# Every engine's loops written out as straight code in a six-part Perceiver kernel

### What is the reference?

```python
x = x + _L0_xattn_ref(_layernorm(x), ctx_4096, ...)   # fake-quantised matmul with the context
x = x + _L0_attn_ref(_layernorm(x), ...)               # 32 heads, 8 key heads, 4-bit weights, RoPE, causal
x = x + _L0_ffn_ref(_layernorm(x), ...)                # sign weights, routed scales
x = x + _L1_xattn_ref(_layernorm(x), ctx_4096, mask, Wq, Wk, Wv, Wo, ...)
x = x + _L1_attn_ref(_layernorm(x), Wq, Wk, Wv, Wo)    # 32 heads of 16
x = x + _L1_ffn_ref(_layernorm(x), ...)                # gate, up, down, 4-bit weights
...
    # _L1_xattn_ref, for each of 16 batches: 32 queries, 512 context rows, 32 heads of 128
    q = (hidden_states @ Wq.T).reshape(bsz, q_len, H, HD).transpose(0, 2, 1, 3)
    k = (cross_attention_states @ Wk.T).reshape(bsz, kv_len, KVH, HD).transpose(0, 2, 1, 3)
    v = (cross_attention_states @ Wv.T).reshape(bsz, kv_len, KVH, HD).transpose(0, 2, 1, 3)
    q = _rmsnorm(q, q_norm_w)
    k = _rmsnorm(jnp.repeat(k, GROUPS, axis=1), k_norm_w)
    scores = jnp.einsum('bhqd,bhkd->bhqk', q, k) * scale + attention_mask[:, :, :, :kv_len]
    probs = jax.nn.softmax(scores, axis=-1)
    out = jnp.einsum('bhqk,bhkd->bhqd', probs, v)
    return out.transpose(0, 2, 1, 3).reshape(bsz, q_len, H * HD) @ Wo.T
```

### What was edited?

Each `Fori` loop in the programs of SyncE, TensorE, VectorE, ScalarE and GpSimd becomes a Python `for`, which runs when the program is built: all passes stand one after the other as instructions, with no backward branch. The pass number is then a Python integer, so each wait compares with a constant and each place is fixed. The order of operations on each engine, the buffers, the transfers and the semaphores stay the same. The diff, cut to one loop of each kind:

```diff
@@ SyncE
-            with sp.Fori(1, NKV) as g:
+            for g in range(1, NKV):
                 for u in range(NU):
                     load_block(u, g, False)
...
@@ blocks(engine, step): TensorE, VectorE, ScalarE and GpSimd
-            with engine.Fori(0, loops) as i:
+            for i in range(0, loops):
                 for j in range(6):
                     step(i * 6 + 8 + j, i + 1, 2 + j, kinds[j % 3], i * 2 + 3 + j // 3 - (j % 3 == 2))
...
@@ TensorE
-            with pe.Fori(2, NKV) as g:
+            for g in range(2, NKV):
                 group(g)
...
-            with pe.Fori(1, NH // NO - 1) as ho:
+            for ho in range(1, NH // NO - 1):
                 for r in range(NO):
                     oproj(ho * NO + r, r)
...
-            with pe.Fori(1, NH // NQ) as hq:
+            for hq in range(1, NH // NQ):
                 for r in range(NQ):
                     qstep(hq * NQ + r, r, True, True)
...
-            with pe.Fori(0, B // 2 - 1) as bp:
+            for bp in range(0, B // 2 - 1):
                 for i in range(2):
                     batch(bp * 2 + (1 + i), 1 - i, True)
...
-            with pe.Fori(NH // 2 // NO, NH // NO - 1) as ho:
+            for ho in range(NH // 2 // NO, NH // NO - 1):
                 for r in range(NO):
                     oproj4(ho * NO + r, r, False)
...
@@ VectorE
-            with ve.Fori(2, NKV - 1) as g:
+            for g in range(2, NKV - 1):
                 group(g, False)
...
-            with ve.Fori(1, B) as b:
+            for b in range(1, B):
                 batch(b, True, True)
...
@@ ScalarE
-            with act.Fori(2, NKV - 1) as g:
+            for g in range(2, NKV - 1):
                 group(g, False)
...
-            with act.Fori(1, B // 2 - 1) as bp:
+            for bp in range(1, B // 2 - 1):
                 for i in range(2):
                     batch(bp * 2 + i, i, True, True, True)
...
@@ GpSimd
-            with pool.Fori(0, NKV - 1) as g:
+            for g in range(0, NKV - 1):
                 group(g, False)
...
-            with pool.Fori(3, NH // NQ) as hq:
+            for hq in range(3, NH // NQ):
                 for r in range(NQ):
                     qstep(hq * NQ + r, r, True, True)
```

More of the change, by code:

```diff
@@ L362, in load_step @@
                         load_kv(r // 2, W, ho * 2 + r // 2 - first, ho * 2 + r // 2 - 1)
-            with sp.Fori(1, NKV // 2) as ho:
+            for ho in range(1, NKV // 2):
                 load_step(ho, "Wk", 0)
-            with sp.Fori(NKV // 2, NKV) as ho:
+            for ho in range(NKV // 2, NKV):
                 load_step(ho, "Wv", NKV)
@@ L392, in _ @@
             sp.dma_start(ctxf[:].rearrange("p c n -> p (c n)").rearrange("p (o n) -> p o n", o=1), A["ctxT"][bass.ds(0, 1)].rearrange("b p n -> p b n")).then_inc(c_loaded, 16)
-            with sp.Fori(1, NH // NQ) as hq:
+            for hq in range(1, NH // NQ):
                 for r in range(NQ):
@@ L437, in _ @@
                 sp.dma_start(dst, A[n]).then_inc(s["f_loaded"], 16)
-            with sp.Fori(2, NH // NO) as ho:
+            for ho in range(2, NH // NO):
                 for r in range(NO):
@@ L454, in _ @@
                 load_g(m, m)
-            with sp.Fori(1, NG // 6) as i:
+            for i in range(1, NG // 6):
                 for q in range(6):
@@ L1184, in _ @@
                 kv_low(a, wkl, wkh, a, 0)
-            with ve.Fori(1, NKV // 2) as ho:
+            for ho in range(1, NKV // 2):
                 ow_step(ho, wkl, wkh, 0)
-            with ve.Fori(NKV // 2, NKV) as ho:
+            for ho in range(NKV // 2, NKV):
                 ow_step(ho, wvl, wvh, NKV)
@@ L1266, in _ @@
                 qstep(n, n, True, n > 0)
-            with ve.Fori(1, NH // NQ - 1) as hq:
+            for hq in range(1, NH // NQ - 1):
                 for r in range(NQ):
@@ L1370, in _ @@
             out_low4(last, B - 1, 1)
-            with ve.Fori(2, NH // NO - 1) as ho:
+            for ho in range(2, NH // NO - 1):
                 for r in range(NO):
@@ L1689, in _ @@
                 kv_split(a, 0, wkh, 0)
-            with act.Fori(1, NKV // 2) as ho:
+            for ho in range(1, NKV // 2):
                 ow_step(ho, wkh, 0, False)
-            with act.Fori(NKV // 2, NKV) as ho:
+            for ho in range(NKV // 2, NKV):
                 ow_step(ho, wvh, NKV, False)
@@ L1760, in _ @@
                 qstep(NQ + c, c, True, True, True)
-            with act.Fori(2, NH // NQ - 1) as hq:
+            for hq in range(2, NH // NQ - 1):
                 for r in range(NQ):
@@ L1856, in _ @@
             out_high4(last, B - 1, 1)
-            with act.Fori(2, NH // NO - 1) as ho:
+            for ho in range(2, NH // NO - 1):
                 for r in range(NO):
```

### What does the profiler show before the change?

How to read it: one execution, slowest core, us unless ns; L and a number is a source line. 1 busy time by engine, 2 the same in 40 slices (tenths; PEclk the granted TensorE clock), 3 DMA queues, 4 the chain that set the end, 5 groups by cost and what they waited for, 6 DMA issues and landing times.

```text
span 1792.4 us, 31062 instructions
## 1 busy us (share of the span) xinstructions
PE 1555.0 (87%) x10841; PEld 756.6 (42%) x10841; DVE 1155.3 (64%) x2025; ACT 976.9 (55%) x1745; POOL 551.8 (31%) x393
## 2 busy tenths in 40 slices
PE   3578777897999999999999999999999969745897
PEld 1235444343343444444444444444444434433332
DVE  6989998666764554555555555455455522787797
ACT  3567675343995564564646646466465522273343
POOL 0267774001874221221212212122221100352232
PEclk9898888997999999999999999999999989866999
DMA  6734342761221221332213222132221243200241
GB/s 213 280 106 130 117 130 70 234 208 54 76 87 37 59 50 47 71 70 50 48 49 71 65 55 48 49 71 60 61 48 36 48 140 111 62 1 10 79 115 59
DMA packets 194365, 151.16 MB, mean 84 GB/s; under 512 B 143133, under 2 KB 147357, under 8 KB 191821
## 3 DMA queue, kind: packets, MB, share of 16 engines
q1 hardware_dynamic: 193724, 148.48, 30.3%
q10 hardware_dynamic: 528, 1.05, 0.2%
HBM read 114.89 MB, written 1.05 MB: 65 GB/s over the span
## 4 chain that ended last, share of the span: by engine, by line
PE 65%; DVE 12%; issue 10%; POOL 7%; DMA 3%; ACT 2%; SPq 0%; POOLq 0%; DVEq 0%; ACTq 0%
PE bank L522 19%; PE bank L523 19%; PE bank L524 19%; PE bank L766 5%; POOL area L1994 2%; DMA area<-in_ctx 2%; POOL Ql L2017 1%; POOL Ql L2077 1%; PE bank L751 1%; DVE area L1071 1%; DVE Ql L1114 1%; DVE area L1078 1%; PE bank L506 1%; POOL area L1977 1%; POOL area L1988 1%
## 5 line engine op out<-in xcount | busy, mean ns | idle before, releaser
L522 PE MATMUL bank<-area 128*128 128x512 f16 (+3 forms) x1792 | 496.4, 310 | 25.8 <-issue 17.0
L524 PE MATMUL bank<-area 128*128 128x512 f16 (+3 forms) x1792 | 497.4, 309 | 0.0
L523 PE MATMUL bank<-area 128*128 128x512 f16 (+3 forms) x1792 | 497.2, 309 | 0.0
L2043 POOL TENSOR_TENSOR area<-area 128x512 f16<-128x512 f32 x128 | 148.1, 1157 | 640.7 <-ACT area L1779 640.7
L522 PEld LDWEIGHTS bank<-area 128*128 128x128 f16 (+1 forms) x1792 | 164.9, 98 | 184.7 <-issue 69.0
L1278 DVE SCALAR_TENSOR_TENSOR area<-bank,area 128x512 f16<-128x512 f32 x128 | 88.6, 692 | 207.1 <-ACT area L1780 207.1
L524 PEld LDWEIGHTS bank<-area 128*128 128x128 f16 (+1 forms) x1792 | 165.0, 98 | 123.8 <-issue 5.4
L523 PEld LDWEIGHTS bank<-area 128*128 128x128 f16 (+1 forms) x1792 | 165.2, 98 | 112.6 <-issue 4.1
L1281 DVE SCALAR_TENSOR_TENSOR area<-bank,area 128x512 f16<-128x512 f32 x128 | 88.4, 691 | 185.5 <-ACT area L1784 185.5
L1784 ACT ACTIVATE area<-bank 128x512 f16<-128x512 f32 x128 | 76.4, 597 | 235.5 <-PE bank L524 234.8
L1778 ACT ACTIVATE area<-bank 128x512 f16<-128x512 f32 x128 | 79.8, 623 | 142.1 <-PE bank L524 142.1
(11 more groups left out here) (246 smaller groups left out, 3025.3 us busy)
## 6 DMA issues: line engine op xcount, KB each, us to landing
area<-in_ctx SPq DMA_DIRECT2D x16, 1024.0 KB, 9.0
xn<-in_ctxT SPq DMA_DIRECT2D x16, 1024.0 KB, 5.0
Qh<-in_g_q SPq DMA_DIRECT2D x33, 256.0 KB, 2.6
area<-in_qw_q SPq DMA_DIRECT2D x32, 256.0 KB, 2.7
area<-in_scales_q SPq DMA_DIRECT2D x32, 256.0 KB, 3.4
area<-in_qw_o SPq DMA_DIRECT2D x32, 256.0 KB, 4.1
area<-in_scales_o SPq DMA_DIRECT2D x32, 256.0 KB, 5.3
area<-in_Wq SPq DMA_DIRECT2D x32, 256.0 KB, 2.7
```

The source lines that it names most:

```text
L522: nc.tensor.matmul(ps, lh, rh, start=first, stop=False)
L523: nc.tensor.matmul(ps, lh, rl, start=False, stop=False)
L524: return nc.tensor.matmul(ps, ll, rh, start=False, stop=last)
L2043: pool.tensor_tensor(ksql[:, j, :], ksq[j % 2], ksqh[:, j, :], ALU.subtract).then_inc(s["q_sql"], 1)
```

### How fast was the old version?

| what | value |
|---|---|
| time, median of three executions | 1799.36 us (1797.54 to 1801.14) |
| time of the profiled execution | 1794.18 us |
| its span | 1792.4 us, 31062 instructions |
| PE busy | 1555.0 us, 87% of the span |
| DVE, ACT, POOL busy | 1155.3, 976.9, 551.8 us |
| chain that ended last | PE 65%, DVE 12%, issue 10%, POOL 7% |
| PE busy, 1200 to 1400 us | 197.16 of 200 us, granted clock 0.99 |
| PE busy, 200 to 400 us | 166.90 of 200 us, granted clock 0.92 |
| instruction queues q8 and q14 | 1.43 MB and 0.21 MB |

### What happened to the run time?

Run time went down by 1.6%.

The changed kernel takes 1770.57 us (median of four executions, 1769.63 to 1773.02) against 1799.98 us before (median of four too): a ratio of 0.984, 95% interval 0.9823 to 0.9857, or 29.4 us. The profiled executions had spans of 1792.4 and 1767.8 us, 24.6 us apart; that of the kernel before took 1794.18 us, nearly 6 us less than the median, so the traces can account for 24.6 us and not for all of the 29.4.

A forecast was written before the change was run, and what follows sets the result against it. The prediction took TensorE as the bound in the context attention. From 1799 us it took 26 for the six batch-loop returns and 18 for the other loops' returns, giving 1755 us, range 1733 to 1780.

The forecast's parts named there:

- Step 1: Context attention: six returns of TensorE's loop over two batches cost about 26 us, 17.0 in gaps, the rest lower-clock matmuls.
- Step 2: Other loops: 21 more TensorE returns, mostly hidden, at 0.96 us each give an estimated 20 us, entered as 18.
- Step 3: Six written-out groups: first-met code comes late, three 5.16 us gaps each, 93 us lost, 1866 us; chance of slower 0.06.

### Why was the prediction right in direction and range and too large in size?

**The main cause.** The changed kernel is 29.4 us faster (1799.98 to 1770.57) because TensorE's loop over the batches of the context attention no longer stalls at its six returns. Those stalls were not the price of a loop. Code comes in pieces of 16.4 KB, 256 instructions, and the body, of 1665 instructions, lay where it touched, as far as the runs show, one piece too many to stay on hand; each return waited while code was fetched again. With every loop kept and all code from TensorE's start moved on by 128 instructions the kernel took 1767.46 us and had no gap; moved by 256 it took 1805.33 us and had all six. In the first of these the instruction queue fetched 34 pieces, the whole program once; in the kernel before 87, and in the second 88. Writing out this one loop alone gave 1769.7 us, and writing out all others but not this one 1769.41 us, since that moved it too.

TensorE's branch at the end of each pass shows the stall itself. Its records (shortest, median and longest in ns; the shortest is the last pass, which doesn't return) in the kernel before, moved by 128 and moved by 256 (L802 is L800 of before):

```profile
L800 PEldq COMPARE_BRANCH  x7: 83/3602/3932, 704.3 to 1380.6; - x7
```

```profile
L802 PEldq COMPARE_BRANCH  x7: 76/207/215, 705.1 to 1355.1; - x7
```

```profile
L802 PEldq COMPARE_BRANCH  x7: 83/3457/3706, 713.8 to 1389.8; - x7
```

The same branch takes 3.6 us or 0.21 us. The first return's branch begins at 704.3 us and TensorE's matmuls end at 705.39, so about the first microsecond of a branch is covered, and one of 0.21 us leaves no gap.

**Step 1, right in size, but not in the cause: six returns of one loop are worth some 26 us, in gaps and in slower matmuls behind them.** From the first to the last score product of the context attention (TensorE's line 766) the kernel before took 868.6 us (564.36 to 1432.98) and the changed one 842.3 (564.89 to 1407.21), 26.3 us less. Of this 17.0 are TensorE's six gaps. The remaining 9.3, some 1.5 us a return, are matmuls at the lower clock behind them, as supposed. Stretches of the kernel before around the first return (columns: length, busy time and count of each engine; then the granted clock, the share of the transfers and GB/s):

```profile
700.00:705.30 5.30, 5.30 (x60) 2.86 (x58) 3.37 (x10) 2.00 (x5) 0.00 (x0) 1.00 0.02 5
705.40:708.50 3.10, 0.00 (x0) 0.00 (x0) 1.43 (x6) 0.00 (x0) 0.00 (x0) 0.91 0.02 5
708.60:711.60 3.00, 3.00 (x8) 1.10 (x9) 0.00 (x0) 0.00 (x0) 0.00 (x0) 0.54 0.03 5
711.70:716.00 4.30, 4.30 (x22) 1.94 (x21) 1.54 (x4) 3.18 (x7) 1.16 (x1) 1.00 0.01 4
```

After 3.1 us without a matmul the granted clock is 0.54 for 3 us, near the lower of its two levels, 1.2 GHz of 2.4, and then 1.00 again. Matmuls of the same shape start 0.43 us apart in the slow stretch and 0.21 us behind it. A third of the price of a return thus follows its gap. But the prediction took this for what a return of the loop costs, and the same loop returned for 0.21 us at another place. Straight code was one cure of two, and that it had anything to cure hung on where the loop happened to lie.

**Step 2, wrong: the other returns, at up to 0.96 us each, are worth another 18 us.** They gave nothing (20 on TensorE, where the prediction counted 21): ahead of the context attention the changed kernel is 0.5 us later than before, and behind it it loses 1.2 us more. The price of 0.96 us for each came from a piece called "issue" in the chain of waits at 197.28 us, in the loop over the groups. That piece was no return. VectorE's own instructions of the kernel before at that place (start us, us):

```profile
195.93 1.15 DVE L1029 SCALAR_TENSOR_TENSOR area<-area 128x512 f32<-128x512 int32 x1
197.22 1.42 DVE L1080 TENSOR_TENSOR area<-area 128x512 f16<-128x512 f32 x1
198.57 0.68 DVE L1029 SCALAR_TENSOR_TENSOR area<-area 128x512 f32<-128x512 int32 x1
```

VectorE is at work on L1080 from 197.22 to 198.6; the chain had given this instruction 0.05 us and called the rest issue. The changed kernel's chain has the same instruction with 1.04 us. Two things keep the other returns free. In the stage of the groups VectorE sets the pace and hardly pauses; 150 to 280 us before, then after:

```profile
150.00:280.00 130.00, 102.68 (x1044) 63.57 (x1042) 128.58 (x156) 95.89 (x171) 94.81 (x66) 0.89 0.42 126
```

```profile
150.00:280.00 130.00, 103.77 (x1050) 64.32 (x1047) 128.58 (x156) 96.81 (x172) 95.76 (x67) 0.91 0.43 127
```

VectorE is busy 128.58 of 130 us in both, so there was nothing for straight code to take away. And a return of a short body doesn't stop TensorE. The branch of its loop over the query heads in the kernel before, then its waits from 480.8 to 538.7 us, TensorE alone, a stretch of this loop that holds several returns:

```profile
L717 PEldq COMPARE_BRANCH  x7: 76/208/208, 461.4 to 538.0; - x7
```

```profile
PE bank L712 <- POOL area L2014: 0.7, 1, 0.7
```

The one pause in 57.9 us is put down to GpSimd. All 20 other returns on TensorE took 0.21 to 0.25 us, and no branch of VectorE, ScalarE or GpSimd over 0.07 us. With three groups of heads in the body of their loop, 1314 instructions, its return left no gap either.

**Step 3, the danger named: code met for the first time comes late, 1866 us.** It did not. The changed kernel fetches 86 pieces, its TensorE program of 21971 instructions once over and about as many as the loops before had fetched, and TensorE has no gap over 0.1 us between 560 and 1400 us. The sign for this danger was misread in the same way as step 2's: a piece of 5.16 us called "issue" at 88.83 us, in the first group. GpSimd's instructions of the kernel before there (idle time before each in brackets):

```profile
88.75 0.78 POOL L1964 TENSOR_TENSOR rstd<-vare,neghalf 128x1 f32<-128x1 f32 x1 [4.52 <-DVE vare L965]
94.03 1.16 POOL L1977 TENSOR_TENSOR area<-area 128x512 f16<-128x512 f32 x1 [4.50 <-ACT area L1576]
```

GpSimd waits 4.50 us for ScalarE. ScalarE's instruction there had waited for TensorE in its turn:

```profile
91.98 0.60 ACT L1558 ACTIVATE xTh<-bank 128x512 f16<-128x512 f32 x1 [5.10 <-PE bank L506]
```

The engines waited for one another; the gap is no sign of late code.

**The forecast.** 1755 us was 15.6 us too low: step 2's 18 us are missing, and the medians gained some 3 us more than the 26.3 of step 1, which no stage of the traces shows and whose cause stays open. The range of 1733 to 1780 us held the time by the strength of step 1. In part that was luck: with every loop kept and the code moved by 128 instructions the kernel was as fast as the changed one, so from such a start the same change would have had no stall to take away.

**How the placement works, as far as the runs show it.** Code comes in pieces: 1.43 MB in 87 of them is 16.4 KB each, 256 instructions of 64 bytes (the size in the built programs). A body of 1665 instructions, 6.5 pieces, touches seven of them or eight, by where it begins. It stalled when it began at instruction 3208 (the kernel before) and at 3464 (moved by 256), one piece apart, and did not at 3336 (moved by 128), 4082 (behind the longer loop over the groups) and 6448 (behind the other loops written out). If the pieces begin 14 to 79 instructions ahead of the program's first one, the two that stalled touch eight pieces and the three others seven; counted from the program's first instruction itself, 4082 would touch eight. That offset is fitted to the runs and not measured. With four batches in the body, 3327 instructions, which can't touch fewer than thirteen pieces, it stalled at both its returns, and in the kernel before 56 pieces were fetched from 700 to 1400 us, about nine for each of the six passes that follow a return. From its second return to just before its third, 818 to 930.5 us, it fetched:

```profile
q8 instruction: 9, 0.15, 0.5%
```

So when the loop doesn't stay whole, all of it is fetched again; by the fit, its eight pieces and the one behind them. One of the nine starts between 818.2 and 818.5 us, while the branch of that return, begun at 817.4, still waits.

The Trainium skill, in "Runtime: NRT & Kernel Launch", section "Instruction fetch mechanics", says that code is refilled in blocks of 16 KiB, that TensorE holds 128 KiB of it, and that a taken branch whose target is outside the current window of two pages must wait for that page. The block agrees with the 16.4 KB here, and the wait at a branch with the 3.6 us above. By this section's figures, as an estimate, eight blocks of which one is fetched ahead would hold a body of seven and lose one of eight. The window of two pages doesn't fit TensorE here: a body of 6.5 pieces was returned over without a gap and without a fetch, and the measurement decides.

### What carries over to other kernels?

Before a loop is written out, compare what the instruction queue fetched with the size of that engine's program: here 1.43 MB against 8709 instructions of 64 bytes, 0.56 MB, said that a loop was fetched anew in each pass, and a gap put down to no engine at a return in the stage that this engine bounds said which, as did a branch of 3.6 us among others of 0.21. This loop was cured by writing it out and by moving it, and an edit ahead of it can bring the stall or take it away, so that 1.6% between two versions of a kernel may come from nothing but where a loop begins. "Issue" in a chain of waits is no proof of late code: look at the engine's own instructions at that time first, and price a return only where that engine stands still.

### What was not expected of the hardware?

The same loop with the same 1665 instructions cost 26 us or nothing by its place in the program: 128 instructions that do no work, put in front, made the kernel 31 us faster (1798.62 to 1767.46 us, medians of their runs), and 128 more took it all back.
